# FFN heads, convolution and recurrence step of a hybrid block rescheduled in one kernel

### What is the reference?

```python
# FFN: 64 experts of width 64, 8 of them chosen per token, and a shared expert of width 256
scores = sigmoid(xf @ router_w.T)
sfc = scores + correction_bias
... # sum of the top 2 of each of 8 groups, best 4 groups kept, best 8 experts kept
tw = tw / (tw.sum(-1) + 1e-20) * 2.5
acc = acc + c[:, None] * (relu(xf @ wu) ** 2 @ wd)        # for each expert
shared = relu(xf @ shared_up_w) ** 2 @ shared_down_w
# mamba: 4 heads of 64 channels, state 128
zxbcdt = x @ W_in                                          # z, xBC, dt
xc = silu(conv_b + sum(conv_w[k] * xp[:, k:k + L] for k in range(4)))
dt = softplus(dt + dt_bias)
dA = exp(dt * -exp(A_log))
h = dA * h + (dt * xh) * B
y = einsum(h, C) + D * xh
y = y * silu(z)
y = y * rsqrt(mean(y * y) + EPS) * norm_w
return y @ W_out
```

### Which lines change?

In the FFN, the head of the first half of the second FFN is woven among the units instead of run ahead of them, with a plan in which all steps of VectorE come before its first unit; the gates of the four shared units go to ScalarE; the router's weight is turned first; the logits of a bank wait only for that bank; the split of x into high and low parts follows the copies. A second sigmoid and a copy on ScalarE become two copies on VectorE. The plans have other places, and a one-element Sqrt is put well ahead of the real one. In the state-space stage, the convolution's partial sums go to two PSUM banks, dt's 16 projections are done in one group early and its softplus chain and the Silus lie between the convolution's blocks. In the step loop, D times x moves to GpSimd (from a copy in SBUF), and VectorE's whole-tile passes for y1 and for the state (two passes and a tile Ht) become four passes per sequence with one head's factor as the scalar, which also add; the sum y3 on GpSimd is gone.

```diff
-AMONG_UNITS = HeadPlan(var=2, rows=(4,) * HT, turn=(4, 8), split=(1, 2), router=11, logits=(13, 14, 15, 16), score=17,
-                       route=18, every=1.8, root=54, newton=55, store=62)
...
+AMONG_UNITS = HeadPlan(var=3, rows=(5, 6, 7, 8, 9, 10, 11, 12), turn=(13, 17), taken=(14, 15, 16, 18, 19, 20), router=21,
+                       logits=(23, 24, 25, 26), score=27, route=28, every=1.25, table=36, root=55, square=57, newton=58, store=63, kept=64)
+BEHIND_HEAD = HeadPlan(var=1, rows=(4,) * HT, turn=(8, 8), taken=(4, 4, 4, 4, 6, 7), router=8,
+                       logits=(8, 8, 12, 13), score=14, route=17, every=1.7, table=30, root=53, square=55, newton=56, store=62, kept=63)
+AHEAD_OF_UNITS = HeadPlan(var=0, rows=(0,) * HT, turn=(0, 0), taken=(0,) * 6, router=0, logits=(0, 0, 0, 0), score=0, route=0,
+                          every=0, table=0, root=4, square=4, newton=0, store=5, kept=0)
...
+        if self.first:
+            yield at.turn[0]
+            pe.wait_ge(router.rw_in, 16)
+            nc.tensor.transpose(self.rw_bank[:, 0:E_ALL], router.rw[:], m.ident[0:E_ALL, 0:E_ALL]).then_inc(router.turned, 1)
...
-            if k == 0:
+            half = 1 + 2 * k // QT
+            if k == 0 and self.before is None and not self.first:
                 yield at.router
                 pe.wait_ge(self.xnT_ready, QH)
                 if not self.spare:
                     pe.wait_ge(self.x_low, QH)
-                if self.before is None:
-                    pe.wait_ge(router.rw_in, 16)
-                    nc.tensor.transpose(self.c_bank[:, 0:E_ALL], router.rw[:], m.ident[0:E_ALL, 0:E_ALL]
-                                        ).then_inc(router.turned, 1)
+                pe.wait_ge(router.rw_in, 16)
+                nc.tensor.transpose(self.c_bank[:, 0:E_ALL], router.rw[:], m.ident[0:E_ALL, 0:E_ALL]
+                                    ).then_inc(router.turned, 1)
             yield at.logits[k]
-            if k == 0 and self.before is None:
+            if self.before is None:
                 pe.wait_ge(router.ready, 1)
+            pe.wait_ge(self.xnT_ready, half)
+            if not self.spare and not self.first:
+                pe.wait_ge(self.x_low, half)
...
-            nc.scalar.activation(score, self.logit_bank, ACT.Sigmoid)
...
-            yield at.route
-            a.wait_ge(self.sums_ready, 1)
-            nc.scalar.copy(t.sfc.rearrange("p t e -> p (t e)"), self.logit_bank).then_inc(self.sums_ready, 1)
+        if not self.spare:
+            yield at.table
+            a.wait_ge(self.score_ready, 1)
+            nc.scalar.activation(t.warm[:], self.m.ones[:, 0:1], ACT.Sqrt).then_inc(self.warmed, 1)
...
+        yield at.square
...
+        if self.first:
+            v.wait_ge(router.turned, 1)
+            nc.vector.tensor_copy(router.rwT[:], self.rw_bank[:, 0:E_ALL]).then_inc(router.ready, 1)
...
+            if not self.spare and not self.first:
+                yield at.taken[3 * j + 1]
                 nc.vector.tensor_copy(self.xh[:, cols], self.turn_bank[j]).then_inc(self.x_high, 1)
-                yield at.turn[j] + at.split[1]
+                yield at.taken[3 * j + 2]
                 v.wait_ge(self.x_high, j + 1)
                 tt(self.xl[:, cols], self.turn_bank[j], self.xh[:, cols].bitcast(F32), ALU.subtract).then_inc(self.x_low, 1)
-        yield at.router + at.split[0] - 1
-        if self.before is None:
+        if self.first:
+            for j in range(QH):
+                cols = slice(j * BANK, (j + 1) * BANK)
+                v.wait_ge(self.xnT_ready, j + 1)
+                nc.vector.tensor_copy(self.xh[:, cols], t.xnT[:, cols]).then_inc(self.x_high, 1)
+                v.wait_ge(self.x_high, j + 1)
+                tt(self.xl[:, cols], t.xnT[:, cols], self.xh[:, cols].bitcast(F32), ALU.subtract).then_inc(self.x_low, 1)
+        yield max(at.router, at.taken[-1])
+        if self.before is None and not self.first:
             v.wait_ge(router.turned, 1)
             nc.vector.tensor_copy(router.rwT[:], self.c_bank[:, 0:E_ALL]).then_inc(router.ready, 1)
...
-            tt(s_bank, score_bank, router.cbias[:].unsqueeze(1).broadcast_to([P, HT, E_ALL]),
-               ALU.add).then_inc(self.sums_ready, 1)
+            ch.add(nc.vector.tensor_copy(score, score_bank))
+            ch.link(tt(s_bank, score_bank, router.cbias[:].unsqueeze(1).broadcast_to([P, HT, E_ALL]), ALU.add))
+            yield more()
+            ch.link(nc.vector.tensor_copy(sfc, s_bank))
...
-                 FfnHead(m, tag, b, tiles, router, xh[b][:], xl[b][:], c_rows, banks, AMONG_UNITS) for b in range(HALVES)]
+                 FfnHead(m, tag, b, tiles, router, xh[b][:], xl[b][:], c_rows, banks,
+                         AMONG_UNITS if first_done else (AHEAD_OF_UNITS, BEHIND_HEAD)[b],
+                         rw_bank=None if b else hid[:, 0, :]) for b in range(HALVES)]
...
             for n in range(ALL_UNITS):
+                if n < early_gates:
+                    a.wait_ge(u.up_done, n + 1)
+                    if n >= GATE_SLOTS:
+                        a.wait_ge(u.square_done, n - GATE_SLOTS + 1)
+                    nc.scalar.activation(gated[:, n % GATE_SLOTS, :], hid[:, n % HID_SLOTS, :], ACT.Relu
+                                         ).then_inc(u.gate_done, 1)
...
+                if n < early_gates:
+                    yield
+                    continue
+                if early_gates and n == early_gates:
+                    v.wait_ge(u.gate_done, early_gates)
...
         def stage_program(head, units, tail, eng):
             def side():
+                if heads[0]:
+                    yield from head(heads[0], eng)
                 yield from head(heads[1], eng)
                 yield from tail(eng)
-            if heads[0]:
-                run(head(heads[0], eng))
             weave(units(eng), side())
...
-                for n in range(NU):
-                    q, blk = n // CB, n % CB
-                    if blk == 0:
-                        pe.wait_ge(ln.ready, q + 1)
-                    if n >= 2:
-                        pe.wait_ge(conv_read, n - 1)
-                    mm(ps[:, 2 + n % 2, :], wx[:, blk, :], xnT[:, q * BANK:(q + 1) * BANK],
-                       start=True, stop=True).then_inc(conv_done, 1)
-                    if n >= 2:
-                        pe.wait_ge(zd_read, n - 1)
-                    mm(ps[:, 4 + n % 2, 0:ZD], xnT[:, n * P:(n + 1) * P], wzd[:],
-                       start=True, stop=True).then_inc(zd_done, 1)
+                for n in range(NU + Z_LAG):
+                    if n < NU:
+                        q, blk = n // CB, n % CB
+                        if blk == 0:
+                            pe.wait_ge(ln.ready, q + 1)
+                        if n >= 2:
+                            pe.wait_ge(conv_read, n - 1)
+                        mm(ps[:, 2 + n % 2, :], wx[:, blk, :], xnT[:, q * BANK:(q + 1) * BANK],
+                           start=True, stop=True).then_inc(conv_done, 1)
+                    if n + 2 < NQ:
+                        ln.tensor_quarter(pe, n + 2)
+                    if DT_FROM <= n < DT_FROM + NQ:
+                        pe.wait_ge(ln.ready, NQ)
+                        for t in range(QT * (n - DT_FROM), QT * (n - DT_FROM + 1)):
+                            last = mm(ps[:, 6, t * SH:(t + 1) * SH], xnT[:, t * P:(t + 1) * P], wzd[:, INNER:ZD],
+                                      start=True, stop=True)
+                        last.then_inc(dt_done, 1)
+                    if n >= Z_LAG:
+                        z = n - Z_LAG
+                        if z == 0:
+                            pe.wait_ge(ln.ready, NQ)
+                        if z >= 2:
+                            pe.wait_ge(z_read, z - 1)
+                        mm(ps[:, 4 + z % 2, 0:INNER], xnT[:, z * P:(z + 1) * P], wzd[:, 0:INNER],
+                           start=True, stop=True).then_inc(z_done, 1)
...
+                def conv_in(n):
                     q, blk = n // CB, n % CB
                     s, c0 = q // 2, (q % 2) * BANK
                     a.wait_ge(conv_done, n + 1)
-                    act(xc[:, blk, s, c0:c0 + BANK], ps[:, 2 + n % 2, :], ACT.Identity,
+                    if n >= 2:
+                        a.wait_ge(conv_ready, n - 1)
+                    act(ps[:, n % 2, :], ps[:, 2 + n % 2, :], ACT.Identity,
                         bias=cbias[:, blk:blk + 1], scale=tap[:, CONV - 1, blk:blk + 1]).then_inc(raw_ready, 1)
                     if s:
                         a.wait_ge(conv_ready, n - 2 * CB + 1 if c0 else CB * (SEQ // BANK - 1) + blk + 1)
                     nc.scalar.copy(raw[:, blk, CONV - 1 + c0:CONV - 1 + c0 + BANK],
                                    ps[:, 2 + n % 2, :]).then_inc(conv_read, 1)
-                    a.wait_ge(zd_done, n + 1)
-                    nc.scalar.copy(dtr[:, n, :], ps[:, 4 + n % 2, INNER:ZD]).then_inc(padded, 1)
```

(112 more changed lines are left out.)

59 lines of the change are left out of this document (27 added, 32 removed).

### What does the profiler show before the change?

How to read it: one execution, slowest core, us unless ns; L and a number is a source line. 1 busy time by engine, 2 the same in 40 slices (tenths; PEclk the granted TensorE clock), 3 DMA queues, 4 the chain that set the end, 5 groups by cost and what they waited for, 6 DMA issues and landing times. The chain is left out here.

```text
span 1071.7 us, 21301 instructions
## 1 busy us (share of the span) xinstructions
PE 948.9 (89%) x7613; PEld 562.8 (53%) x7613; DVE 793.7 (74%) x2112; ACT 683.1 (64%) x1065; POOL 498.7 (47%) x542
## 2 busy tenths in 40 slices
PE   3899999999999999878999999782887269999998
PEld 1423333333333333336887888532666148878886
DVE  7689999999999999757686555496876675775553
ACT  5216666666666666465888888496333138888886
POOL 4401102101210110206898999516662038988997
PEclk9659999999999999898999999896988569999999
DMA  4950224141314320006666577100000046667973
GB/s 97 254 160 10 83 71 93 37 117 49 81 44 122 58 47 2 2 12 164 180 189 176 168 190 195 30 1 0 0 0 1 3 111 173 194 170 164 216 193 97
DMA packets 80614, 105.93 MB, mean 99 GB/s; under 512 B 18252, under 2 KB 41602, under 8 KB 80514
## 3 DMA queue, kind: packets, MB, share of 16 engines
q1 hardware_dynamic: 78631, 102.43, 36.8%
q10 hardware_dynamic: 1883, 2.21, 0.7%
HBM read 95.84 MB, written 8.52 MB: 97 GB/s over the span
## 5 line engine op out<-in xcount | busy, mean ns | idle before, releaser
L801 POOL TENSOR_TENSOR f_act_low<-f_act,f_act_high 128x512 fp32r<-128x512 f32 x272 | 347.7, 1295 | 142.9 <-ACT f_act_high L777 135.2
L1710 DVE CUSTOM_DVE_ANT_0 at_rows<-at_rows,at_table_max 128x512 f32<-128x512 f32 x512 | 343.0, 716 | 41.2 <-PE at_rows L1488 31.7
L1657 ACT ACTIVATE at_prob<-at_cols 128x1024 f32<-128x1024 f32 x256 | 248.2, 1021 | 160.1 <-PE at_cols L1529 160.1
L816 DVE SCALAR_TENSOR_TENSOR f_gated<-f_hid,f_cw 128x512 f32<-128x512 f32 x256 | 175.9, 691 | 131.8 <-ACT f_act L782 90.4
L782 ACT ACTIVATE f_act<-f_gated 128x512 f32<-128x512 f32 x272 | 171.8, 632 | 86.5 <-DVE f_gated L816 68.9
L777 ACT CAST f_act_high<-f_act 128x512 fp32r<-128x512 f32 x272 | 164.7, 606 | 0.0
L1541 PE MATMUL at_pv<-at_prob,at_v_stack 128*32 128x512 f32 x1024 | 138.1, 612 | 0.4 <-ACT at_prob L1657 0.4
L1529 PE MATMUL at_cols<-at_table_cols,flip_sum 64*64 64x512 f16 x2048 | 138.4, 382 | 0.0
L1488 PE MATMUL at_rows<-at_k_stack,at_q_stack 48*64 48x512 bf16 x1024 | 117.6, 410 | 4.2 <-DVE at_maxima L1710 2.6
L748 PE MATMUL f_acc<-f_act_high,wd_high 128*128 128x512 f32 x272 | 107.8, 396 | 3.8 <-POOL f_act_low L801 3.8
L748 PE MATMUL f_acc<-f_act_high,wd_low 128*128 128x512 f32 x272 | 106.3, 391 | 0.0
(11 more groups left out here) (341 smaller groups left out, 1269.5 us busy)
## 6 DMA issues: line engine op xcount, KB each, us to landing
f_cw<-f_c_rows SPq DMA_DIRECT2D x256, 256.0 KB, 4.4
at_table_cols<-bias_rows SPq DMA_DIRECT2D x64, 124.0 KB, 4.5
at_table_max<-bias_rows SPq DMA_DIRECT2D x12, 480.0 KB, 4.5
at_q_stack<-q_parts SPq DMA_DIRECT2D x32, 96.0 KB, 2.5
at_k_stack<-k_parts SPq DMA_DIRECT2D x24, 96.0 KB, 3.3
at_raw_weights<-in_L_ffn_up_w_dram SPq DMA_DIRECT2D x8, 256.0 KB, 4.2
at_raw_weights<-in_L_ffn_down_w_dram SPq DMA_DIRECT2D x8, 256.0 KB, 5.5
at_table_max<-bias_rows ACTq DMA_DIRECT2D x4, 480.0 KB, 6.7
```

Source lines behind the costliest of these rows:

```text
L801: nc.gpsimd.tensor_tensor(act_l[:, n % PART_SLOTS, :], act[:, n % ACT_SLOTS, :], act_h[:, n % PART_SLOTS, :].bitcast(F32), ALU.subtract).t ...
L816: ins = nc.vector.scalar_tensor_tensor(out=gated[:, n % GATE_SLOTS, :], in0=hid[:, n % HID_SLOTS, :], scalar=0.0, in1=cw[:, k % C_SLOTS, u ...
L1657: act(prob[:, S % 2, 2 * hp:2 * hp + 2, :], s2[:, hp, :, :], ACT.Exp).then_inc(exp_done, 1)
L1710: nc.vector.tensor_tensor_reduce(out=slot, in0=slot, in1=t_max[:, 2 * p.hp + j, c:c + BANK][:, ::-1], scale=1.0, scalar=-3.0e38, op0=ALU.a ...
```

### How long did it take before?

| what | us |
|---|---|
| median of 3 runs (lowest, highest) | 1070.11 (1068.12, 1075.61) |
| profiled execution: its time, its span | 1073.45, 1071.7 |
| first FFN's last units end, state-space stage runs | about 690, 692 to 832 |
| step loop of the state-space stage starts (chunk copies) | 743.0 |
| TensorE busy in 760 to 830 (70 us) | 59.1 |
| second FFN: rows scaled, first up matmul, end | 833.3, 865.1, 1071.7 |
| PE records in 955 to 1000 (45 us), six to a unit | 204 |
| TensorE busy, granted clock in 830 to 865 | 7.2, 0.53 |
| L816 relu times share, PSUM and SBUF in, 128x512, mean | 0.691 |

### Faster or slower?

New time over old: 0.976, so faster.

The changed kernel takes 1045.74 us in the median of 4 runs (1042.79 to 1048.19), the kernel before 1069.11 us in 4 runs on the same chip (1066.93 to 1075.61). The ratio is 0.976, 95% interval 0.973 to 0.980: 2.4% faster. The profiled executions span 1071.7 and 1044.1 us, 27.6 us apart. Of these, 3.2 us lie in the attention stage (the copy of the first shares starts at 478.5 and 475.3 us), which the change does not touch; its profiled execution of before was itself some 4 us above its median.

A forecast was written before the change was run, and what follows sets the result against it. Three places with own bounds: VectorE's passes in the convolution, TensorE in the loop, the wait for logits in the second FFN. 8 + 6 + 3.5 + 1 + 1 = 19.5 us, less 1.5 for ScalarE's crowding: 1070.1 - 18 = 1052 us, range 1041 to 1062.

The forecast's parts named there:

- Convolution phase: State-space stage, 696.1 to 742.8 us: cheaper passes with PSUM about 5 us, softplus chain under the blocks 4 more; counted 8.
- Step loop: State-space loop: VectorE loses Ht and dx, gains small per-head passes; 0.4 us saved per chunk, 6 us in 16.
- TensorE leaves no room for more: Step loop: TensorE, busy 59.1 of 70 us, was said to limit the gain to 6 us.
- Second FFN's logits: Head of the second FFN: logits start at 840.3 us though the first bank's copy ends at 836.3; 3.5 us to gain.
- Weaving the first head in: Second FFN: shared units already filled the wait for the shares, so moving them ahead gives only about 1 us.
- Places in both FFNs: Both FFN stages: smoother placing of the second head's work among the units gives 1 us.
- The strongest rival: Step loop: 128 small passes at 0.35 us add about 13 us; with head units hitting routing, about 1073 us; no separate chance.

### Why was the prediction right in its total, and wrong in most of its terms?

The prediction said 1052 us (1041 to 1062), faster by 18 us; the kernel took 1045.7, faster by 23.4. Direction and size of the total were right. That the size fits is in part luck: one term was 6 us too large, and the others together, with one that was not forecast, were larger than forecast by more than that.

The gain has no single cause. Of the 24.4 us between the traces 12.1 lie in the two FFNs and 12.3 in the state-space stage; a run with the old FFN code and the new state-space stage kept 13.2 us. The two largest single causes are in the step loop and in the first FFN. In the loop, the product of D and x (dx) moved off VectorE, and the first of the two passes of the state update (Ht, the state times its decay), which GpSimd held up, went away: 8.6 us. In the first FFN, TensorE no longer stands 4.7 us in its own order before transposes whose rows are not ready: 4.5 us.

- **Convolution phase, forecast 8 us, measured 1.8 (up to 3.0 in other kernels with this code): the worst term.** The step that failed was the price of a pass: I took 794 ns as the price with both tensors in SBUF and 691 ns, from another pass, as that with PSUM. The mean was made by one pass of 2877 ns held up by GpSimd; the median was 752 ns before and about 750 after. From the first pass to the end of the last it is 39.5 us before and 39.8 after: the hold-up of 2.1 us is gone, but VectorE now waits 3.1 us for ScalarE inside the phase. Moving the softplus chain under the blocks did take it off the end, for 2.4 us and not the 4 forecast: ScalarE's last gates and Silus and a 1.28 us table load end the phase now, and from the end of the last pass to the exponentials it is 3.4 us instead of 5.8. With the partial sums back in SBUF the phase was 3.4 us longer, because GpSimd's chain and VectorE's passes then block each other. So the PSUM banks are what makes the overlap cheap.
- **Step loop, forecast 6 us, measured 8.6.** The forecast's own prices (0.8 for Ht, 0.4 for D times x, 0.8 for two more passes, less 1.6 for the small ones) give 0.44 us a chunk and 7.0 us in 16, not 6. The price of the small passes (0.2 us each) was right, 0.21. Taking D times x off VectorE is worth 0.65 us in a steady step: put back alone, a step took 7.62 instead of 6.97 us and the loop 62.6 instead of 58.7, by VectorE's own work, with TensorE waiting for it only 0.5 us in all. The step that failed was to count 798 ns as the price of the Ht pass. It is 0.41 us at its shortest, and the rest is a collision with a pass of 1.04 us on GpSimd (R, the input of the decay's sums). I counted the per-head passes as a gain in work; in work they are none, since with the two-pass update put back alone a step was 0.1 us shorter. With D times x on VectorE, the two passes and the old order on GpSimd together cost 1.00 us a step more than the two passes in the new order (7.38 to 8.38 us), and the old order without the two passes costs nothing (7.63 us both ways). So either edit, the per-head passes or the new order of R, takes away what the collision costs; in the new order some of it is left in the Ht pass (0.66 us) without making the loop longer. In the kernel before, three of the eight steps had the collision and took 9.26 us, those between 8.05, which makes 3.6 us of the loop, an estimate.
- **What the loop leaves open.** With D times x, the two-pass update and the old order all put back the loop took 67.4 us, next to 67.3 before, but its steady steps took 8.39 us and those before 8.66; that remainder is not isolated. The first step of the new loop costs more than the old one did: 10.32 us at a granted clock of 0.79, against 8.53 us at 0.90. The wait of TensorE for dx, 8.8 us before, was 0.5 us with D times x on VectorE and no Ht pass, 4.6 us from 745 to 795 us with Ht, and 10.2 us in that time with Ht in collision. The forecast read it as the price of dx; it was mostly that of the passes ahead of dx.
- **"TensorE leaves no room for more": wrong.** TensorE was busy 58 of 68 us, but at a granted clock of 0.91, and it waited 8.8 us. In the steps after the first, the changed loop has clock 1.00, and 6.6 us of busy time in 6.95 us. Only now is there little room.
- **End of the loop to the second FFN, not forecast: 2.0 us (1.2 to 2.1 in the kernels with this code).** VectorE waited 2.08 us for the last squares before and 0.62 after; y3 no longer stands between the last y2 and them. This is read from the traces, no run isolates it.
- **Second FFN's logits, forecast 3.5 us, 2.3 measured, 1.3 left at the copy of the shares.** The logits of a bank now wait for that bank only, and they start 6.3 us into the stage instead of 8.5. But the load of the router's weight (2.2 us) entered the chain, and one pass of VectorE took 1.12 us, where its shortest took 0.20, while GpSimd ran a low part.
- **Weaving the first head in, forecast about 1 us: missed.** The second FFN gained 7.6 us in all, 1.3 of them up to the copy of the shares, so 6.3 lie behind it. I said that the shared units filled the wait for the shares anyway. They did, at a granted clock of 0.54 (865 to 870 us), and then the eight row passes of the second half took 4.1 us beside GpSimd, while TensorE stood 4.0 us before their transposes: the first gate with a share came at 876.5 us, 11.3 us behind the copy of the shares; now 8.7. With the units already under way, the same eight passes run beside an idle GpSimd in 2.1 us, in the wait for the shares. With all places of the second head put back, but the weaving kept, the part from the first gate with a share lost nothing (191.4 us to the end, 191.6 after), so the gain is not in the places. The woven head, its early units and the gates on ScalarE are left, and these are not told apart from each other.
- **Places in both FFNs, forecast 1 us: first FFN alone 4.5.** With the old places it took 206.8 us instead of 201.5, and TensorE again waited 4.0 us for the scaled rows. TensorE takes its work in order; its transposes stood at unit 4, right where VectorE began the rows. With the rows at one place again but the transposes at unit 13, at most 1.1 us came back, which is inside the spread of 201.5 to 203.1 us. So the distance between producer and consumer in TensorE's order counts; that the passes are spread is not shown to matter. The router's and the root's places went back together with the transposes and are not told apart, but the wait of 4.0 us is most of the 5.2.

The strongest rival, small passes of 0.35 us, did not come: the four passes of a sequence take 0.85 us.

### What carries over to other kernels?

Before counting a pass at its mean, look at its minimum and median beside what GpSimd does meanwhile: here a pass whose mean was twice its minimum (798 and 407 ns) was in a collision, and a new order on the other engine took its cost away. For work woven into a tuned loop, place the consumer on the in-order engine several units behind its producer; that was worth 4.5 us here, and spreading the producer at most 1.1. Work in the shadow of a transfer was free here even where it was badly ordered, so it is a place to move work to first. And compare loops step by step: two loops of 67.3 and 67.4 us were made of quite different steps.

### What did the runs show of the hardware?

- VectorE and GpSimd hold each other up, and which of them loses depends on who comes first. Ht took 0.41 to 1.24 us beside R; R 1.04 to about 1.2 us where Ht comes first; short GpSimd operations 0.37 to 0.71 us beside 0.75 us VectorE passes with both tensors in SBUF, whose median does not change. The Trainium skill, page SBUF — State Buffer, section Who interferes with whom, says that issue order decides who blocks. The traces agree: Ht takes 0.42 us where it starts 0.10 us ahead of R, which then takes about 1.2 us, and 1.24 us where it starts 0.09 us behind an R of 1.04 us.
- Eight `TENSOR_SCALAR` passes of 128x128 from SBUF to SBUF took 2.1 us in a row beside an idle GpSimd and 4.1 us beside a busy one, where six took 0.33 to 0.34 us and two 1.38 and 1.30 us. The same section counts `tensor_scalar` among the operations whose two-port mode takes the shared pair; the two numbers agree with that. The mode itself is not in the trace.
- A `SCALAR_TENSOR_TENSOR` of 128x512 took about 750 ns in the convolution, with its third operand in SBUF or in PSUM, and 691 ns in the FFN. The first has a scalar for each partition, the second a constant; other differences (which operand lies in PSUM) are not excluded.
- The first step of the new loop is slower than the rest in every run, and its length goes with the granted clock: with the loop's code unchanged it took 9.23 us at 0.93, 9.49 at 0.90, 10.15 at 0.81 and 10.32 at 0.79, and 6.97 us in the steps afterwards at 1.00. What holds the clock down there was not tried.
